# Layernorm statistics from bn_stats and bn_aggr on VectorE, in place of a sum on VectorE and a square on ScalarE

**Trace summary.** One profiled execution on the slowest core, in us unless ns is written; L12 is line 12 of the kernel. 1 busy time (PEld: TensorE's weight loads), 2 busy tenths in 40 slices (PEclk: granted clock), 3 DMA queues, 4 the chain that ended last, 5 costly groups with the idle time before them and its releaser, 6 DMA issues.

```text
span 3217.6 us, 31650 instructions; the slowest of 8 cores (3205.0 to 3217.6 us)
## 1 busy us (share of the span) xinstructions
PE 2517.6 (78%) x12624; PEld 1160.2 (36%) x12624; DVE 946.5 (29%) x1140; ACT 851.0 (26%) x1140; POOL 56.6 (2%) x109
## 2 busy tenths in 40 slices
PE   1256777777777777744545599999999999999997
PEld 0123333334333343321111144444444444444443
DVE  0453333333333333322021223222222222232222
ACT  0454333333333333311000131312122221313030
POOL 0000000000000000000100000000000000000000
PEclk9977999999999999856666699999999999999999
DMA  7733111112111111032322210101010110101012
GB/s 104 160 130 92 20 20 20 20 23 38 20 20 20 20 20 21 30 115 73 101 77 79 79 59 10 59 20 50 30 47 32 40 40 30 49 20 59 20 40 105
DMA packets 32400, 162.09 MB, mean 50 GB/s; under 512 B 4128, under 2 KB 4176, under 8 KB 24832
## 3 DMA queue, kind: packets, MB, share of 16 engines
q0 software_dynamic: 10368, 67.78, 9.9%
q1 hardware_dynamic: 21888, 92.28, 8.6%
HBM read 185.74 MB, written 16.78 MB: 63 GB/s over the span
## 4 chain that ended last, share of the span: by engine, by line
PE 66%; DVE 11%; ACT 7%; issue 7%; DMA 5%; another core or an unknown queue 3%; DVEq 0%; ACTq 0%; POOLq 0%; POOL 0%; SPq 0%
PE PB L183 35%; PE SC L183 13%; PE PJP L183 13%; DVE STAT L183 6%; DMA WOC<-wo_bf 5%; PE TP L183 3%; PE OP L183 3%; DVE YS L183 2%; ACT VF L183 1%; ACT PS L183 1%; ACT PT L183 1%; DVE SC L183 1%; DVE PS L183 1%; ACT PTB L183 1%
## 5 line engine op out<-in xcount | busy, mean ns | idle before, releaser
L183 PE MATMUL PJP<-XHF,WQKVB 128*128 128x512 bf16 x2048 | 489.4, 394 | 18.9 <-ACT KS L183 15.6
L183 PE MATMUL PB<-YF,GD 128*128 128x512 bf16 x2048 | 457.9, 382 | 21.0 <-DVE YS L183 18.3
L183 PE MATMUL PB<-YF,UD 128*128 128x512 bf16 x2048 | 452.5, 379 | 0.0
L183 PEld LDWEIGHTS PJP<-XHF,WQKVB 128*128 128x128 bf16 x2048 | 206.4, 102 | 277.5 <-issue 68.3
L183 PE MATMUL SC<-WOC,OS 128*128 128x512 bf16 x512 | 194.9, 537 | 141.5 <-DMA WOC<-wo_bf 122.7
L183 PEld LDWEIGHTS PB<-YF,GD 128*128 128x128 bf16 x2048 | 201.1, 98 | 268.4 <-issue 31.9
L183 PEld LDWEIGHTS PB<-YF,UD 128*128 128x128 bf16 x2048 | 200.4, 98 | 241.7
L183 DVE SCALAR_TENSOR_TENSOR HBUF<-PB,USC,SIG 128x1024 bf16<-128x1024 f32 x64 | 82.1, 1283 | 682.9 <-PE PB L183 682.9
L183 ACT ACTIVATE SIG<-PB,GSC 128x1024 f32<-128x1024 f32 x64 | 71.3, 1114 | 739.8 <-PE PB L183 739.7
L183 PE MATMUL SC<-DDG,HBUF 128*128 128x512 bf16 x1024 | 226.2, 379 | 12.4 <-DVE HBUF L183 12.4
L183 PE MATMUL PB<-DDG,HBUF 128*128 128x512 bf16 x1024 | 226.2, 379 | 0.0
(11 more groups left out here) (74 smaller groups left out, 1762.8 us busy)
## 6 DMA issues: line engine op xcount, KB each, us to landing
GUD<-u_blob SPq DMA_DIRECT2D x64, 768.0 KB, 4.2
WQKVB<-f_blob POOLq DMA_DIRECT2D x16, 1536.0 KB, 11.7
XT<-x_full SPq DMA_DIRECT2D x16, 1024.0 KB, 4.8
WOC<-wo_bf SPq DMA_DIRECT2D x64, 256.0 KB, 2.8
WOC<-wo_bf POOLq DMA_DIRECT2D x64, 256.0 KB, 2.9
wo_bf<-f_blob POOLq DMA_DIRECT2D x1, 8192.0 KB, 95.6
XT<-x_q SPq DMA_DIRECT2D x8, 1024.0 KB, 5.2
YS<-x_q POOLq DMA_DIRECT2D x8, 1024.0 KB, 5.7
```

The lines of the kernel that those rows point to most:

```text
L183: r = getattr(e, meth)(*args, **kw)
```

**Old kernel.**

| what | us |
|---|---|
| time, median of 2 runs | 3218.82 (3217.95 to 3219.70) |
| profiled execution, its own time | 3219.16 |
| span of its slowest core (core 0); of all cores | 3217.6; 3205.0 to 3217.6 |
| busy PE / DVE / ACT, share of the span | 78% / 29% / 26% |
| granted TensorE clock, mean of core 0 | 0.910 |
| chain that ended last: PE / DVE / ACT / issue / DMA | 66% / 11% / 7% / 7% / 5% |
| core 0, 40 to 170 us: PE / DVE / ACT busy | 22.63 / 48.61 / 45.55 |
| core 0, 205 to 240 us: PE / DVE / ACT busy | 18.81 / 17.43 / 18.80 |

**Reference program.**

```python
def _layernorm(x, axis=-1, eps=1e-5):
    m = jnp.mean(x, axis=axis, keepdims=True)
    v = jnp.var(x, axis=axis, keepdims=True)
    return (x - m) / jnp.sqrt(v + eps)

# x: [4, 2048, 2048] f32; 16 heads of 128; the FFN has 8192 inner columns, weights in uint8
x = x + _L0_attn_ref(_layernorm(x, axis=-1), Wqkv, bqkv, Wo, bo)     # q, k, v, causal softmax, Wo
x = x + _L0_ffn_ref(_layernorm(x, axis=-1), gate_w, gate_scale,
                    up_w, up_scale, down_w, down_scale)              # silu(gate) * up, then down
```

**Change tried.**

`ln_stats` no longer lets ScalarE square the tile with an accumulated sum while VectorE reduces it. VectorE runs four `bn_stats` over 512 columns each and one `bn_aggr` that yields mean and variance; ScalarE keeps the square root. The norm subtracts the mean where it added its negative. STAT grows to 128 columns, the scaled query bias moves to a buffer of its own, and XT is released by the norm alone.

```diff
-    def ln_stats(src_ap, statbase, sq_buf, ready_ev, sq_ready=None):
+    def ln_stats(src_ap, statbase, ready_ev):
...
         p.wait("vector", ready_ev)
-        ev_ns = p.op("vector", "reduce_sum", ns, src_ap, axis=AX, negate=True,
-                     inc=SV)
-        p.wait("scalar", [ready_ev, sq_ready])
-        ev_sq = p.op("scalar", "activation", sq_buf[:, :], src_ap, AF.Square,
-                     accum_out=ms, inc=SS)
-        p.wait("vector", ev_ns)
-        ev_a = p.op("vector", "tensor_scalar_mul", ns, ns, 1.0 / DM, inc=SV)
-        p.wait("vector", ev_a)
-        ev_b = p.op("vector", "tensor_tensor", m2, ns, ns, ALU.mult, inc=SV)
-        p.wait("vector", [ev_sq, ev_b])
-        ev_var = p.op("vector", "scalar_tensor_tensor", var, ms, 1.0 / DM, m2,
-                      op0=ALU.mult, op1=ALU.subtract, inc=SV)
-        p.wait("scalar", ev_var)
-        ev_sd = p.op("scalar", "activation", sd, var, AF.Sqrt, bias=EPSC,
-                     inc=SS)
+        ev_b = None
+        for q in range(4):
+            ev_b = p.op("vector", "bn_stats", bst[:, 6 * q:6 * q + 6],
+                        src_ap[:, q * 512:(q + 1) * 512],
+                        inc=SV if q == 3 else None)
+        p.wait("vector", ev_b)
+        ev_a = p.op("vector", "bn_aggr", mv, bst, inc=SV)
+        p.wait("scalar", ev_a)
+        ev_sd = p.op("scalar", "activation", sd, mv[:, 1:2], AF.Sqrt,
+                     bias=EPSC, inc=SS)
         p.wait("vector", ev_sd)
         ev_ln = p.op("vector", "reciprocal", rstd, sd, inc=SV)
-        return ns, rstd, ev_ln, ev_sq
+        return mv[:, 0:1], rstd, ev_ln
...
         ev_norm = p.op("vector", "tensor_scalar", XTM[par][:, :], XT[par][:, :],
-                       ns, rstd, op0=ALU.add, op1=ALU.mult, inc=SV)
-        xt_rel[par] = [ev_norm, ev_sq]
-        xt_readers[par] = [ev_norm, ev_sq]
+                       mean, rstd, op0=ALU.subtract, op1=ALU.mult, inc=SV)
+        xt_rel[par] = [ev_norm]
+        xt_readers[par] = [ev_norm]
```

More of the change, by code:

```diff
@@ L232, in build_nc @@
     USC = at("USC", [128, 64], F32, 21.25)
-    STAT = at("STAT", [128, 64], F32, 21.5)
+    STAT = at("STAT", [128, 128], F32, 21.5)
+    QBSB = at("QBSB", [128, 16], F32, 206.5)
     XHF = at("XHF", [128, NCH * 2048], BF16, 22)
@@ L271, in build_nc @@
     taps = []
-    EPSC = STAT[:, 63:64]
+    EPSC = STAT[:, 127:128]
     p.op("vector", "memset", EPSC, EPS)
-    QBS = STAT[:, 40:56]
+    QBS = QBSB[:, :]
     tap_evs = []
@@ L318, in build_nc @@
                   RS128, inc=SV)
-    def ln_stats(src_ap, statbase, sq_buf, ready_ev, sq_ready=None):
[L321 to L326, removed]
-        p.wait("vector", ready_ev)
-        ev_ns = p.op("vector", "reduce_sum", ns, src_ap, axis=AX, negate=True,
-                     inc=SV)
-        p.wait("scalar", [ready_ev, sq_ready])
-        ev_sq = p.op("scalar", "activation", sq_buf[:, :], src_ap, AF.Square,
-                     accum_out=ms, inc=SS)
-        p.wait("vector", ev_ns)
-        ev_a = p.op("vector", "tensor_scalar_mul", ns, ns, 1.0 / DM, inc=SV)
-        p.wait("vector", ev_a)
-        ev_b = p.op("vector", "tensor_tensor", m2, ns, ns, ALU.mult, inc=SV)
-        p.wait("vector", [ev_sq, ev_b])
-        ev_var = p.op("vector", "scalar_tensor_tensor", var, ms, 1.0 / DM, m2,
-                      op0=ALU.mult, op1=ALU.subtract, inc=SV)
-        p.wait("scalar", ev_var)
-        ev_sd = p.op("scalar", "activation", sd, var, AF.Sqrt, bias=EPSC,
-                     inc=SS)
+    def ln_stats(src_ap, statbase, ready_ev):
+        bst = STAT[:, statbase:statbase + 24]
+        mv = STAT[:, statbase + 24:statbase + 26]
+        sd = STAT[:, statbase + 26:statbase + 27]
+        rstd = STAT[:, statbase + 27:statbase + 28]
+        p.wait("vector", ready_ev)
+        ev_b = None
[8 more added lines that the diff above has]
+                     bias=EPSC, inc=SS)
         p.wait("vector", ev_sd)
         ev_ln = p.op("vector", "reciprocal", rstd, sd, inc=SV)
-        return ns, rstd, ev_ln, ev_sq
+        return mv[:, 0:1], rstd, ev_ln
     tp_rel = [None, None]
@@ L514, in build_nc @@
                     dma=True)
-        ns, rstd, ev_ln, ev_sq = ln_stats(XT[par][:, :], par * 8, XTM[par], ev_x,
-                                          sq_ready=xtm_rel[par])
+        mean, rstd, ev_ln = ln_stats(XT[par][:, :], par * 32, ev_x)
         p.wait("vector", [ev_ln, xtm_rel[par]])
         ev_norm = p.op("vector", "tensor_scalar", XTM[par][:, :], XT[par][:, :],
-                       ns, rstd, op0=ALU.add, op1=ALU.mult, inc=SV)
-        xt_rel[par] = [ev_norm, ev_sq]
-        xt_readers[par] = [ev_norm, ev_sq]
+                       mean, rstd, op0=ALU.subtract, op1=ALU.mult, inc=SV)
+        xt_rel[par] = [ev_norm]
+        xt_readers[par] = [ev_norm]
         if pend is not None:
@@ L605, in build_nc @@
             nb = 2 * (j + 1)
-            sl = 16 + 4 * (j % 2)
+            sl = 112 + 4 * (j % 2)
             mneg = STAT[:, sl:sl + 1]
@@ L725, in build_nc @@
             ready = [ev_y[(j, 0)], ev_y[(j, 1)]]
-            ns, rstd, ev_ln, _ = ln_stats(ytile, 32 + par * 8, YTM[par], ready,
-                                          sq_ready=ytm_rel[par])
+            mean, rstd, ev_ln = ln_stats(ytile, 56 + par * 28, ready)
             p.wait("vector", [ev_ln, ytm_rel[par]])
             ev_norm = p.op("vector", "tensor_scalar", YTM[par][:, :], ytile,
-                           ns, rstd, op0=ALU.add, op1=ALU.mult, inc=SV)
+                           mean, rstd, op0=ALU.subtract, op1=ALU.mult, inc=SV)
             ev_t, ev_c = transpose16(YTM[par], YF, j * 128, 1024, ev_norm,
```

**After the run.** The kernel now needs 0.72% less time.

The changed kernel took 3196.3 to 3197.8 us, against 3218.0 to 3222.8 us for the kernel before. The ratio is 0.9928, with a 95% interval of 0.9914 to 0.9942: 0.7% faster, some 23 us (19 to 28 us). Executions in which the cores of one die or both ran at a lower clock are left out of both.

A forecast was written before the change was run, and what follows sets the result against it. The prediction took a chain through ScalarE to bound the first layernorm's tiles before projection units, VectorE the others, with attention and FFN, most of the time, unchanged: 3219 - 14 - 2 = 3203 us, between 3192 and 3216 us.

The forecast's parts named there:

- Six places at 2.3 us each, 14 us: First layernorm, tiles followed by a projection unit: the root starts about 2.3 us earlier in six places, 14 us off.
- The tiles bound by VectorE: no change: First layernorm's other tiles: four passes (2.8 us) replace a 2.28 us reduction, fewer small steps return 0.5 us; within 0.3 us each.
- The second layernorm, 2 us in all: Inside the Wo stage: with the square beside VectorE's chain, not ahead of it, 0 to 0.5 us per tile, 2 us.
- The risk named, that `bn_stats` passes over its data twice: VectorE, both layernorms: 2.3 us more on each of 32 tiles, less the 14, kernel about 3275 us.

**Why the prediction was right, and where its sum was short.**

The forecast was 3203 us, 0.5% less than before, and within 2%. The change took 0.7% off, to about 3197 us. Direction, range and mechanism were right; the sum was short by 7 us, about a third of the gain, since it put two terms at nothing that came to 3 to 4 us each.

**Main cause.** In the first layernorm of the kernel before, ScalarE evacuated a projection unit (sixteen matmuls of 512 columns, put in between two tiles), then squared the next tile (1.90 us and 0.19 us readout), then waited for VectorE's variance, took the root, and only then copied the transposes that TensorE stood waiting for. With `bn_stats` only the root is left between. On core 0 TensorE's wait fell from 3.56 to 1.14 us in three places and from 3.92 to 1.14 us in two; in a sixth, where ScalarE also copies out V, the time from one norm to the next, less the unit itself, fell by 2.42 us as well. That makes 4 x 2.42 + 2 x 2.78 = 15.2 us of the 23.3 us that the stretch from first to last norm lost (188.3 to 165.0 us). Two runs show it from both sides. With the square alone put back into the changed kernel, used by nobody, TensorE waited 3.03 us again and the stretch took 179.1 us, 14.1 us given back; the kernel took 3202.6 to 3206.0 us. With the square cut to 64 columns in the kernel before, VectorE untouched, the stretch took 175.9 us, 12.4 us less than before.

**Six places at 2.3 us each, 14 us.** This term said that the root could start 2.3 us earlier behind each of six units. Right to about a microsecond: they gave 15.2 us. The places were counted from VectorE's waits for the square, which summed to 38.9 us; but the price was not taken from that sum. It came from the instructions that leave the chain between evacuation and root. About half of those 38.9 us, 19 us on core 0, was VectorE waiting for the projection unit itself to end. After the change it still waited 19.5 us in these six places, now for the root.

**The tiles bound by VectorE: no change.** The other tiles wait for VectorE alone, and the forecast left them as they were. This term was mis-sized. It was set to zero because four passes of 0.69 us, a time read from a reduction, were summed to 2.8 us. Back to back they took 2.47 us, though one alone takes 0.68 us, and the one small step in place of three outweighed the 0.19 us more. The period from tile to tile went from 5.15 to 4.93 us, some 0.24 us in the median, on 17 intervals between norms beside the six: about 4 us.

**The clock: missing in the sum.** The prediction took the projection units as fixed. TensorE's clock has two levels, 1.2 and 2.4 GHz, and the granted clock from 170 to 260 us rose from 0.70 to 0.79 on core 0 (0.74 to 0.79 as a mean of the cores), once TensorE stood idle 1.14 us and not 3.56 us behind such a unit. The eight units added up to 40.4 us where they had been 44.2 us: 3.8 us. The Trainium skill, in TensorE: Matmul & The Clock Gate, Part 1, states that the array is throttled by default and activity releases it; the trace agrees in direction. By the same page of the Trainium skill (Part 1) 512 columns take 0.427 us at the low and 0.216 us at the high clock from start to start; sixteen of them would make 6.8 and 3.5 us, an estimate, and the units here took 3.61 to 6.55 us. That activity raises this clock was shown with six spare matmuls put into one of TensorE's waits at each of the 16 tiles of the sequence: in the kernel before they brought the clock of that stretch to 0.89 on core 0, the units to 35.0 us and the stretch to 178.5 us. That the clock was not the main cause was shown by the same matmuls in both kernels: the change then still took 23.4 us off the stretch, of which 4.7 us were shorter units.

The three make 15.2 + 4.1 + 3.8 = 23.1 us, against 23.3 us measured. The first is core 0's and the last a mean of six cores, but the same comes out without mixing them: taken interval by interval on the six cores whose records are complete, the six places without their units lost 15.5 us, the units 3.8 us and the other 17 intervals without their units 3.8 us, of 23.1 us on these cores. Of the last, 1.0 us lies in the first interval, which is mostly the wait for the loads at the start, so VectorE's steps alone are nearer 3 us than 4. With the square alone put back, the six places had 11.4 us of their 15.5 us again, that is 1.9 us each. The other 4.1 us stayed off, since ScalarE no longer waited there for the variance step on VectorE.

**The second layernorm, 2 us in all.** Right: 313.2 to 311.1 us. There the square ran beside VectorE's reduction. With the square put back the second layernorm took 311.5 us, and with the square cut to 64 columns but VectorE as before 314.2 us, so the 2 us are VectorE's fewer steps.

**The risk named, that `bn_stats` passes over its data twice,** did not come: 0.68 us for 512 columns, as a reduction of that width took from PSUM (0.69 us). Its price was also added up wrongly: 2.3 us on each of 32 tiles, less the 14 us, make about 3278 us and not 3275 us.

Open is why the attention, whose instructions did not change, took between 1095.2 and 1102.3 us as a mean of the cores in these six kernels, one profiled execution each: 1.6 us more with the change than before, and up to 7 us between any two. So the stretch says more than the total about parts of that size; no run isolated it.

**What to carry to other kernels.**

Work that leaves an engine paid here only where it stood between a wait's cause and its end: of 62 us that ScalarE lost, about 23 us came off the kernel, and 3 to 4 us of these came from VectorE's own steps and 4 us from faster matmuls. Find the places where the next engine's wait ends on it, count them, and price each by the instructions that leave between the two, not by the wait that the profile shows. Then look at the granted clock of the same stretch: where it is below full, as it was here, a shorter idle time on TensorE can also shorten the matmuls around it.

**What the runs showed of the hardware.**

- Four `bn_stats` of 128x512 f32 from SBUF took 2.47 us in a row and `bn_aggr` over their 24 values 0.26 us; one sum over the same 2048 columns took 2.28 us. Mean and variance so cost VectorE 0.45 us more than the sum alone, and ScalarE nothing but the root.
- A ScalarE activation with an accumulated sum was followed by a readout of its own of 0.19 us, for 64 columns (0.26 us) as for 2048 (1.91 us).
- Useless matmuls made a kernel's useful ones faster: the eight units went from 44.2 to 35.0 us when six of them filled one of TensorE's waits at each tile, and to 30.3 us in the changed kernel, where full clock would be 8 x 3.62 = 29.0 us. Yet the kernel before gained only 0.13% by it (0.9987, 0.9974 to 0.9999): the mean span of its cores fell by 7.9 us, the slowest core by 4.6 us.
